# Attention of a hybrid layer: query and key channels made per token tile, half of the value products and the fillers between the head sums moved, one gate share issued earlier

### Which function is being tuned?

```python
def _l2_normalize(t):
    n = jnp.sqrt(jnp.sum(t * t, axis=-1, keepdims=True))
    return t / jnp.maximum(n, EPS)
# attention over the batch of 4 (L is the 512 positions, taken one by one: N), 16 heads of 8
qkv = x @ in_proj_weight.T + in_proj_bias
q, k, v = jnp.split(qkv, 3, axis=-1)
q, k, v = (to_heads(q), to_heads(k), to_heads(v))
ls = jnp.exp(jnp.minimum(logit_scale, LOGIT_SCALE_MAX))
attn = jnp.einsum('nhld,nhmd->nhlm', _l2_normalize(q), _l2_normalize(k)) * ls
attn = jax.nn.softmax(attn, axis=-1)
o = jnp.einsum('nhlm,nhmd->nhld', attn, v) * head_scale
return o.reshape(L, N, C) @ out_w.T + out_b
# end of the mixture: act = (up + 1) * gate * sigmoid(1.702 * gate), w the router's two kept shares
down = jnp.einsum('tei,eih->teh', act, down_proj) + down_bias
out = jnp.einsum('teh,te->th', down, w)
```

### Which lines change?

Keys and queries are multiplied per token tile (four products of 128 columns, key before query in each tile, in place of two of 256), each as soon as its own tile of `aT` is copied; the four fillers ahead of them are gone, and the readers wait for both tiles' counts. The values of batch rows 2 and 3 are multiplied after the first tile's head sums of the products, with two fillers behind them, where they stood ahead of both tiles' sums with three and four fillers. In both mixtures `share(3)` is issued ahead of `down(0)`.

```diff
--- before.py
+++ after.py
@@ -693,7 +693,7 @@
             for t in range(NOWN):
                 act.wait_ge(xnT_psum, NOWN + t + 1)
                 copy(aT[:, t * P:(t + 1) * P], xnT_bank[t], aT_ready)
-            act.wait_ge(k_psum, 1)
+            act.wait_ge(k_psum, NOWN)
             act.activation(ksq[:, :, :, :], pT[1][:, 0:TOK].rearrange("p (m l) -> p m l", m=NB).unsqueeze(2).to_broadcast(
                 [P, NB, 2, CH]), ACT.Square).then_inc(sq_ready, 1)
             copy(kc[:, :], pT[1][:, 0:TOK], k_ready)
@@ -1070,7 +1070,7 @@
             experts(0)
             normal_rows(1)
 
-            dve.wait_ge(q_psum, 1)
+            dve.wait_ge(q_psum, NOWN)
             dve.tensor_copy(qc[:, :], pT[0][:, 0:TOK]).then_inc(prod_ready, 1)
             dve.wait_ge(prod_ready, 1)
             dve.wait_ge(k_ready, 1)
@@ -1468,9 +1468,9 @@
                 pe.wait_ge(gub_made, 3)
                 for t in range(NOWN):
                     pe.matmul([pZ[1], pS][t][:, 0:DM], wT[:, t * P:(t + 1) * P], down_bias[:, :], start=True, stop=False)
+                share(3)
                 pe.wait_ge(dn_in, 16)
                 down(0)
-                share(3)
                 for q in range(1, NQ):
                     down(q)
 
@@ -1482,20 +1482,23 @@
             pe.wait_ge(av_ready, NQ + 1)
             for dst, name in ((pT[0], "q"), (pT[1], "k")):
                 pe.matmul(dst[:, 0:TOK], brow[:, BIAS[name][0]:BIAS[name][1]],
-                          ones_r[:, :].unsqueeze(1).to_broadcast([CH, NOWN, P]), start=True, stop=False)
+                          ones_r[:, :].unsqueeze(1).to_broadcast([CH, NOWN, P]), start=True, stop=False,
+                          skip_group_check=True)
             for t in range(NB):
                 bias_rows(pX[0][:, t * DM:(t + 1) * DM], "v", start=t == 0, stop=False)
             turn_rows(1, (8, 5))
-            keep_busy(4, WxT[:, HI, 0, 0:P], WxT[:, HI, 0, :])
-            pe.wait_ge(aT_ready, NOWN)
             pe.wait_ge(att_in, 16)
 
-            def channels(dst, n, done):
-
-                pe.matmul(dst[:, 0:TOK], attw[:, n * DM:(n + 1) * DM], aT[:, :], start=False, stop=True).then_inc(done, 1)
-
-            channels(pT[1], 1, k_psum)
-            channels(pT[0], 0, q_psum)
+            def channels(dst, n, t, done):
+
+                c = slice(t * P, (t + 1) * P)
+                pe.matmul(dst[:, c], attw[:, n * DM:(n + 1) * DM], aT[:, c], start=False, stop=True,
+                          skip_group_check=True).then_inc(done, 1)
+
+            for t in range(NOWN):
+                pe.wait_ge(aT_ready, t + 1)
+                channels(pT[1], 1, t, k_psum)
+                channels(pT[0], 0, t, q_psum)
             pe.wait_ge(aT2_ready, 1)
             pe.wait_ge(vw_made, 2)
 
@@ -1518,9 +1521,10 @@
                 ins = pe.matmul(n2_bank[:, t * AH:(t + 1) * AH], qsq[:, t * P:(t + 1) * P], heads[:, :], start=True,
                                 stop=True)
             ins.then_inc(head_psum, 1)
-            values((2, 3))
             for t in range(NOWN):
-                keep_busy((3, 4)[t], WxT[:, HI, 0, 0:P], WxT[:, HI, 0, :])
+                if t:
+                    values((2, 3))
+                    keep_busy(2, WxT[:, HI, 0, 0:P], WxT[:, HI, 0, :])
                 pe.wait_ge(prod_ready, t + 2)
                 for m in range(NB):
                     at = (t * NB + m) * AH
```

### What did one profiled run look like?

One profiled execution on the slowest core, in us unless ns is written; L12 is line 12 of the kernel. 1 busy time (PEld: TensorE's weight loads), 2 busy tenths in 40 slices (PEclk: granted clock), 3 DMA queues, 4 the chain that ended last, 5 costly groups with the idle time before them and its releaser, 6 DMA issues.

```text
span 114.5 us, 2361 instructions; the slowest of 8 cores (112.3 to 114.5 us)
## 1 busy us (share of the span) xinstructions
PE 105.8 (92%) x892; PEld 96.6 (84%) x892; DVE 72.0 (63%) x220; ACT 55.1 (48%) x127; POOL 34.4 (30%) x68
## 2 busy tenths in 40 slices
PE   0949999999999999999999899999999969999991
PEld 0319899999999998999888698899989968888991
DVE  0369599679381954904655964698626684666962
ACT  0309469952458952027325353998025011159900
POOL 6983145599508050003300150014140000300320
PEclk9999999999999999999999999999999999999999
DMA  2859996000000000000000000000000000000001
GB/s 60 92 110 315 315 287 230 0 0 3 3 0 6 0 0 0 6 0 0 0 6 0 0 0 6 0 0 0 3 0 6 0 0 0 0 0 6 0 0 46
DMA packets 2255, 4.29 MB, mean 37 GB/s; under 512 B 538, under 2 KB 1218, under 8 KB 2116
## 3 DMA queue, kind: packets, MB, share of 16 engines
q1 hardware_dynamic: 1936, 4.04, 12.8%
q10 hardware_dynamic: 308, 0.10, 0.4%
HBM read 4.01 MB, written 0.13 MB: 36 GB/s over the span
## 4 chain that ended last, share of the span: by engine, by line
PE 82%; DVE 7%; DMA 6%; issue 1%; ACT 1%; ACTq 0%; DVEq 0%
PE convA L1133 10%; PE stateEven L1214 10%; PE convB L1133 9%; DMA cols<-in_cols 6%; PE convC L1133 5%; PE stateEven L1206 4%; PE stateOdd L1445 3%; PE small L1445 3%; PE turnA L1133 3%; PE turnB L1133 2%; PE stateOdd L1206 2%; PE convC L1344 2%; PE stateOdd L1133 2%; PE small L1165 2%; PE convB L1527 1%; PE small L1128 1%
## 5 line engine op out<-in xcount | busy, mean ns | idle before, releaser
L356 POOL TENSOR_TENSOR lr<-lv,minus_half 128x1 f32<-128x1 f32 (+1 forms) x10 | 7.6, 756 | 20.6 <-DVE lv L948 16.6
L1133 PE MATMUL convA<-WxT,hT 128*128 128x256 f32 x84 | 12.6, 292 | 0.0
L1214 PE MATMUL stateEven<-WxT 128*128 128x256 f32 x70 | 11.2, 297 | 0.0
L1133 PEld LDWEIGHTS convA<-WxT,hT 128*128 128x128 f32 x84 | 10.9, 189 | 0.2
L1214 PEld LDWEIGHTS stateEven<-WxT 128*128 128x128 f32 x70 | 9.3, 193 | 0.2
L474 POOL TENSOR_SCALAR xc<-xc 128x512 f32<-128x512 f32 x4 | 3.3, 815 | 18.4 <-ACT xc L668 18.4
L731 DVE BATCH_NORM_STATS2 bst<-x 128x6 f32<-128x128 f32 x16 | 3.5, 281 | 5.6 <-DMA x<-in_x 5.6
L593 ACT ACTIVATE xc<-xc 128x512 f32<-128x512 f32 x7 | 4.2, 626 | 5.5 <-DVE xc L781 5.5
L868 DVE TENSOR_TENSOR xs<-xc,dec 128x512 f32<-128x512 f32 x6 | 4.0, 689 | 4.1 <-ACT xc L593 4.1
L1019 DVE TENSOR_TENSOR xc<-xc,xs 128x512 f32<-128x512 f32 (+1 forms) x10 | 5.7, 584 | 0.3
L1133 PE MATMUL convB<-WxT,hT 128*128 128x256 f32 x36 | 5.4, 293 | 0.0
(11 more groups left out here) (326 smaller groups left out, 293.7 us busy)
## 6 DMA issues: line engine op xcount, KB each, us to landing
x<-in_x SPq DMA_DIRECT2D x4, 256.0 KB, 7.3
gu_raw<-in_gu SPq DMA_DIRECT2D x1, 1024.0 KB, 12.0
wzbc<-in_wzbc SPq DMA_DIRECT2D x1, 640.0 KB, 9.9
wdn<-in_dn SPq DMA_DIRECT2D x1, 512.0 KB, 12.3
attw<-in_att SPq DMA_DIRECT2D x1, 256.0 KB, 10.4
wx<-in_wx SPq DMA_DIRECT2D x1, 128.0 KB, 6.7
conv_bias<-in_bias SPq DMA_DIRECT2D x1, 128.0 KB, 7.9
WoT<-in_wo SPq DMA_DIRECT2D x1, 128.0 KB, 11.8
```

The costliest lines, as they stand in the source:

```text
L356: pool.tensor_tensor(dst, src, minus_half[:, 0:n], ALU.pow).then_inc(done[1], 1)
L1133: ins = pe.matmul(dst, left(a), right(b), start=start and n == 0, stop=stop and n == 2, skip_group_check=shared_bank)
L1214: pe.matmul(where[:, 0:rows.shape[1]], weights, rows, start=True, stop=True)
```

### How fast was the old version?

| what | us |
|---|---|
| time, median of 3 runs (lowest to highest) | 118.44 (117.9 to 118.87) |
| time of the profiled execution | 116.24 |
| its span on the slowest core (spans of the 8 cores) | 114.5 (112.3 to 114.5) |
| TensorE busy in it | 105.8 (92%) |
| VectorE busy | 72.0 (63%) |
| ScalarE busy | 55.1 (48%) |
| GpSimd busy | 34.4 (30%) |
| TensorE's share of the chain that ended last | 82% |

### What was expected?

One chain, gapless on TensorE from the second mixture to the scores on VectorE, was taken as the bound. About 0.45 us (channels) and 0.67 us (head sums) made 1.1 us earlier, passed on: 117.35 us, range 116.9 to 118.1.

### What happened to the run time?

The edit cost 0.95% of the run time.

The changed kernel took 117.72 us (median of 21 executions; 118.44 us for the kernel before, also of 21). Over the executions that nothing else disturbed the ratio of the two is 1.0095 (95% interval 1.007 to 1.012), so the change makes the kernel 0.95% slower, though the medians of all executions run the other way. The lowest times, 117.07 against 116.07 us, agree with the ratio.

A forecast was written before the change was run, and what follows sets the result against it.

The forecast's parts named there:

- every filler on TensorE is paid for: Second mixture's start to the attention's scores: TensorE runs without a gap, so fillers cost time, up to VectorE's 0.81 us wait.
- strongest way to the other side: Later products: fewer fillers show idle time, clock halves, costing about 2 us, ending at 119.4; slower by over 1% given 0.04.
- channels' part: Attention's keys and queries: four 0.47 us fillers go; TensorE gains about 0.45 us, VectorE's chain about 0.40 us.
- with no wait to speak of: Attention's channels: the second tile's two products follow the first tile's almost without waiting; keys end about 85.15, not 85.55.
- head sums' part: Between the attention's head sums: seven fillers of 0.35 and 0.57 us become two, about 0.25 us; 0.67 us less.
- VectorE's limit: Scores' start on VectorE: the gain is capped at 0.81 + 0.40 = 1.2 us, above TensorE's 1.1 us.
- the earlier share: Both mixtures: ends VectorE's 0.29 us wait, but TensorE's down products run without a gap, so nothing is counted.

### Why was the prediction wrong?

The prediction was 117.35 us, a gain of about 1.1 us. The kernel became 0.95% slower. That the median of all its executions, 117.72 us, lies within the predicted 116.9 to 118.1 us is luck: the gain did not come, and the forecast was counted from 118.44 us, while the execution from which its rows were read took 116.24.

**The main cause: TensorE's granted clock falls to half in the attention, on most cores, because nine of the eleven fillers that stood between the second turned tile and the last head sums are gone.** Fillers are products that no one reads. Counted per core and execution, with a mean granted clock below 0.99 taken as a fall, the kernel before fell in none of 176 beside the experiments (0.999 or more in each), the changed kernel in 120 of 168. The fall is from 2.4 GHz to 1.2 GHz, the lower of the clock's two levels. On the cores at 0.970 the attention took 13.36 to 13.37 us, against 11.41 on cores of the same execution whose clock stayed and 12.21 before: the change gains 0.80 us, the fall costs 1.96, and 1.16 us are lost, about the 1.1 us measured (0.95% of 118.44). Every one of the 21 executions had at least one such core, and in 17 of them the slowest core stood at 0.971 or lower. That the missing fillers are the cause is shown by five fillers put into the changed kernel between the head sums of the squares and the first tile's head sums of the products: falls went from 27 of 40 core executions to 3 of 32 on the same chip, though work was added.

**What the engine did before it fell.** It was not recorded as idle: on a core that fell, TensorE was busy for 1.00 us of each us before the fall and after it. What had changed was what kept it busy. The head sums stream 16 columns each, and the wide products among them (fillers of 256 columns, values of 128) had become fewer and had moved behind the first sums. Amount counts most: with the second half of the values behind the first sums, so that the narrow sums run back to back, and the four fillers ahead of the channels kept, seven fillers between the two groups of product sums gave falls in 3 of 32 core executions and two fillers in 34 of 80, on one chip. Order seems to count too: with two fillers left in either case, the values ahead of the first sums gave 17 of 40, behind them 147 of 208 (all runs of the changed kernel together); these were not run side by side.

The Trainium skill, "TensorE: Matmul & The Clock Gate", Part 1, says that a gate passes all or half of the clock's pulses according to how busy TensorE has lately been; the two levels agree with the windows here, which show 1.00 and 0.50 (0.64 where the change falls inside one). Its section "HAM oscillation — how this bites in real kernels" names gaps in which TensorE idles as what brings a fall; here the clock fell with TensorE recorded as busy throughout, so for this kernel the measurement decides: as far as the record goes, in which the ends of the products are modelled, no idle gap was needed.

**The step that failed** was "every filler on TensorE is paid for": the fillers were booked as cost alone. They lay on the chain, and each did cost its time, but they also held the clock. The sum had no term for that, and the runs put 1.96 us in its place against a gain of 0.80. The prediction did name a fall of the clock to half as its strongest way to the other side, at 119.4 us, and the ratio puts the changed kernel at 119.6 us (118.44 x 1.0095) on the scale of before; but its range ended at 118.1 us. Its way there was only half right. It had TensorE show idle time, where TensorE was recorded as busy. That its "about 2 us" met the 1.96 us is luck: it stood without a working, beside a fall of "a microsecond or more", while the clock was at half for nearly 7 us on a core that fell to 0.970. A clock of 1.000 on every core, in a stretch of narrow products that had been laced with eleven fillers, did not say what kept it there; the fillers had a part in it.

**The gain at full clock was over-sized.** It came to 0.80 us and not 1.1.

- The channels' part (keys and queries per token tile, four fillers gone) was put at 0.40 to 0.45 us and is worth 0.21 us (12.21 to 12.00 us with that part alone). The second tile's keys took 0.40 us on the chain, where the first tile's took 0.23: on core 2 they begin at 85.83 us, just after that tile's copy ends at 85.78. The values behind them took 0.68 us in place of 0.44: they begin at 86.50 us, just after the reordered copy ends at 86.45. The second tile was to follow "with no wait to speak of"; that was wrong.
- The head sums' part (the second half of the values moved, two fillers in place of seven) was put at 0.67 us and gave 0.60 us (12.21 to 11.61 us with that part alone, where the clock stayed). VectorE's limit was not reached: at full clock 0.22 us of its wait for the last head sum was left.

**Counting nothing for the earlier share was right.** VectorE's wait of 0.29 us ahead of its last gate product is gone, and the end of the mixture takes what it took: from the down products' bias to the first product of the attention 4.13 us before (77.31 to 81.44) and after (78.29 to 82.42).

What stays open: how far the order and how far the amount weigh for one filler more or less, and which number of fillers, in which places, would give the least time. It is also open whether the fillers act by their width or by the time that they put between the narrow sums: no run had a pause in their place. And the loss of 0.95% need not show in every execution. In 15 of the 22 executions of the kernel before beside the experiments the slowest core took 115.9 to 117.9 us at a full clock, in the other seven 113.9 to 115.1; with five fillers put into the changed kernel, a core that kept its clock took 118.0 us and had been late from the start, by a wait of 3.54 us for a load. A core that is late with a full clock can hide a fall on another, which would explain why the medians of all executions show no loss; no run tests this. Four or five executions of a kernel do not settle differences of half a per cent in the time of the slowest core; the falls and the attention's length on each core do not depend on that.

### What carries over to other kernels?

A filler on the chain is not pure cost where the work around it is narrow: before taking it out, ask whether the full clock in that stretch is there because of it, and give the fall a real chance. Look at the granted clock of every core, not at busy shares: TensorE was busy throughout the fall. As the slowest core sets the time, a fall on one core in eight can be enough to undo a gain on all of them.

### What did the runs show of the hardware that was not expected?

The cores of one execution, with the same program, differ in whether and when they fall: 11.41, 11.83 or 13.37 us for the same stretch. A late fall cost little: on core 0, at 0.985, the clock was at half from about 88.4 to 91.6 us, after VectorE had taken the last head sums at 87.90 us, so the fall lay mostly under the wait for the softmax and cost 0.42 us.

Fillers meant for a wait can outlast it at half clock. The 15 fillers under the softmax took 2.04 us on core 3, which kept its clock, and TensorE then waited 0.86 us for VectorE; on core 2, at 0.970, they took 3.40 us, and the products behind them followed with no wait. From the start of the scores on VectorE to these products it took 3.67 us on core 2 (92.62 to 96.29) and 3.10 on core 3 (89.88 to 92.98). So some 0.57 us of the 1.96 us that the deep fall cost there came with these fillers; 1.47 us had been lost up to the scores, where VectorE's wait for the last head sum was 1.69 us against 0.22.
